# Attention extras added on the four 64x64 corners of the array instead of by full-array matmuls

## What was changed

The extras of s and t are now issued for the halves of the partitions separately, each matmul on a 64x64 corner of the array: s takes the two corners on the diagonal, t the two others. So the lower rows of a table of t land on the upper output partitions and the other way round, which is why the tables for t are stored with their halves swapped. The falloff is no longer dist times a diagonal slope table: it is computed in f32 by VectorE, rounded to bf16 for s and split in three bf16 parts for t. The score heads are unchanged.

```diff
             def alibi_tables():
-                full = [P, H, P]
-                dve.tensor_copy(const["dist"][:, :], const["dist32"][:, :])
+                full, few = [P, H, P], [P, HB, P]
+                first = HB * heads_of(0)
+                turned, left, parts3 = const["fall_turned"][:, 0, :, :], const["fall_turned"][:, 1, :, :], const["fall_parts"]
                 dve.tensor_tensor(const["falloff"][:, :, :], const["dist32"][:, :].unsqueeze(1).to_broadcast(full),
                                   const["neg_alpha"][:, :].unsqueeze(2).to_broadcast(full), ALU.mult)
-                for k in range(3):
-                    op = dve.tensor_tensor(const["slope"][:, k, :, :], const["ident16"][:, :].unsqueeze(1).to_broadcast(full),
-                                           const["alpha_parts"][:, k, :].unsqueeze(2).to_broadcast(full), ALU.mult)
-                op.then_inc(tables_ready, 1)
+                then(dve.tensor_tensor(turned, const["turned32"][:, :].unsqueeze(1).to_broadcast(few),
+                                       const["neg_alpha"][:, first:first + HB].unsqueeze(2).to_broadcast(few), ALU.mult))
+                dve.tensor_copy(const["fall16"][:, :, :], const["falloff"][:, :, :])
+                then(dve.tensor_copy(parts3[:, 0, :, :], turned))
+                then(dve.tensor_tensor(left, turned, parts3[:, 0, :, :], ALU.subtract))
+                then(dve.tensor_copy(parts3[:, 1, :, :], left))
+                dve.tensor_tensor(parts3[:, 2, :, :], left, parts3[:, 1, :, :], ALU.subtract).then_inc(tables_ready, 1)
...
             def scores(m, c, extra):
...
-                if extra == "alibi":
-                    pe.matmul(ps_s[:, c % 2, :], const["dist"][:, :], const["slope"][:, 0, HB * c:HB * (c + 1), :],
-                              start=True, stop=False, skip_group_check=True)
-                if extra == "causal":
-                    pe.matmul(ps_s[:, c % 2, :], const["ident16"][:, :], const["mask_qk"][:, :, :],
-                              start=True, stop=False, skip_group_check=True)
...
             def scores_t(n, c, extra):
...
-                blk = heads_of(c)
-                if extra == "alibi" and not falls_on_dve(n, c):
-                    for k in range(3):
-                        pe.matmul(ps_t[:, c % 2, :], const["dist"][:, :], const["slope"][:, k, HB * blk:HB * (blk + 1), :],
-                                  start=k == 0, stop=False, skip_group_check=True)
-                if extra == "causal":
-                    pe.matmul(ps_t[:, c % 2, :], const["ident16"][:, :], const["mask_kq"][:, :, :],
-                              start=True, stop=False, skip_group_check=True)
+
+            lower, upper = slice(0, HALF), slice(HALF, P)
+
+            def extra_s(c, extra, rows):
+                if extra is not None:
+                    table = const["fall16"][rows, HB * c:HB * (c + 1), :] if extra == "alibi" else const["mask_qk"][rows, :, :]
+                    pe.matmul(ps_s[rows, c % 2, :], const["ident16"][rows, rows], table,
+                              start=True, stop=False, tile_position=(rows.start, rows.start), skip_group_check=True)
+
+            def extra_t(c, table, rows, first):
+                out = lower if rows is upper else upper
+                pe.matmul(ps_t[out, c % 2, :], const["ident16"][rows, rows], table[rows, :, :],
+                          start=first, stop=False, tile_position=(rows.start, out.start), skip_group_check=True)
+
+            def extras(n, c, of_s, of_t):
+                tables = [const["mask_kq"]] if of_t == "causal" else []
+                if of_t == "alibi" and not falls_on_dve(n, c):
+                    tables = [const["fall_parts"][:, k, :, :] for k in range(3)]
+                for rows in (lower, upper):
+                    extra_s(c, of_s, rows)
+                    if tables:
+                        extra_t(c, tables[0], rows, True)
+                for table in tables[1:]:
+                    for rows in (lower, upper):
+                        extra_t(c, table, rows, False)
...
                         if seq_on(n):
                             scores_t(n, c, extra_n)
+                        extras(n, c, extra_m, extra_n)
```

More of the change, by code:

```diff
@@ L733, in setup_stage @@
         pos, neg, low = sb("pos", [P, H]), sb("neg", [P, H]), sb("low", [P, H])
-        rest = sb("rest", [P, H])
-        part, neg_alpha = const["alpha_parts"], const["neg_alpha"]
+        neg_alpha = const["neg_alpha"]
         landed, step, act_step, loaded = sem("landed"), sem("step"), sem("act_step"), sem("loaded")
@@ L788, in _ @@
             then(dve.scalar_tensor_tensor(out=neg_alpha[:, :], in0=pos[:, :], scalar=-1.0, in1=neg[:, :], op0=ALU.mult, op1=ALU.subtract))
[L789 to L792, removed]
             then(dve.tensor_copy(const["ident16"][:, :], const["ident"][:, :]))
@@ L1385, in decoder @@
                 hT = sb0("hT", [P, NSEQ * P])
-                const["dist"] = sb0("dist", [P, P], BF16)
-                const["slope"] = sb0("slope", [P, 3, H, P], BF16)
-                const["falloff"] = sb0("falloff", [P, H, P])
+                const["falloff"], const["fall16"] = sb0("falloff", [P, H, P]), sb0("fall16", [P, H, P], BF16)
+                const["fall_turned"], const["fall_parts"] = sb0("fall_turned", [P, 2, HB, P]), sb0("fall_parts", [P, 3, HB, P], BF16)
+                const["turned32"] = sb0("turned32", [P, P])
                 const["mask_qk"] = sb0("mask_qk", [P, HB, P], BF16)
@@ L1392, in decoder, with turned @@
                 const["mask_qk32"], const["mask_kq32"] = sb0("mask_qk32", [P, P]), sb0("mask_kq32", [P, P])
-                const["neg_alpha"], const["alpha_parts"] = sb0("neg_alpha", [P, H]), sb0("alpha_parts", [P, 3, H], BF16)
-                first = [(const["ident"][:, :], a["c_ident"]), (const["dist32"][:, :], a["c_dist"])] + loads[0]
-                later = [(const["mask_qk32"][:, :], a["c_mask"]), (const["mask_kq32"][:, :], a["c_mask_t"])] + loads[1] + loads[2] + loads[3]
+                const["neg_alpha"] = sb0("neg_alpha", [P, H])
+                def turned(tile, dram):
+                    return [(tile[0:HALF, :], dram[HALF:, :]), (tile[HALF:, :], dram[0:HALF, :])]
+                first = [(const["ident"][:, :], a["c_ident"]), (const["dist32"][:, :], a["c_dist"])] + turned(const["turned32"], a["c_dist"]) + loads[0]
+                later = [(const["mask_qk32"][:, :], a["c_mask"])] + turned(const["mask_kq32"], a["c_mask_t"]) + loads[1] + loads[2] + loads[3]
                 setup_stage(nc, const, a["L0_attn_decay_alpha"], first)
```

## What the kernel has to compute

```python
# part 0, falloff: alpha = softplus(decay_alpha), dist = |k - q|
logits = einsum('bhqd,bhkd->bhqk', q, k) / sqrt(8) - alpha[:, None, None] * dist
# part 1, causal
scores = where(tril, einsum('bhse,bhte->bhst', q, k) * scale, finfo.min)
# part 2, cross attention: no mask, keys and values from ctx
# in each part: softmax over the keys, times v, output projection
```

## The kernel as it stood

| | before |
|---|---|
| median of 3 runs | 1262.65 us |
| the profiled execution, its own time | 1263.71 us |
| its span in the trace | 1261.9 us |
| TensorE matmuls busy | 1011.7 us (80%) |
| VectorE busy | 798.4 us (63%) |
| ScalarE busy | 711.8 us (56%) |
| GpSimd busy | 624.8 us (50%) |
| granted TensorE clock, mean | 0.882 |
| falloff matmuls on s (128 instructions), on t (96), one of them | 389 ns, 379 ns, median |
| mask matmuls on s (128), on t (128), one of them | 389 ns, 379 ns, median |

### Profiler output for the unedited kernel

The page is one execution under the profiler, slowest core; times in us unless marked ns, Lnnn a source line. Parts: engine busy times, 40 slices in busy tenths (PEclk is TensorE's granted clock), DMA queues, the critical chain, the costliest instruction groups (busy, mean ns, idle before and its releaser), DMA issues. The chain is left out here.

```text
span 1261.9 us, 36623 instructions
## 1 busy us (share of the span) xinstructions
PE 1011.7 (80%) x12121; PEld 671.3 (53%) x12207; DVE 798.4 (63%) x2100; ACT 711.8 (56%) x1501; POOL 624.8 (50%) x724
## 2 busy tenths in 40 slices
PE   1699998999999999999553993799993532299996
PEld 0345554554445445555442992456552322199996
DVE  6488888875655557777552661677765646066664
ACT  3256655666665567777212992388772210189896
POOL 5534433443343234541255884655503177478786
PEclk9589999999999999999755996599997655599998
DMA  4422321232123234421451432333201272244353
GB/s 109 102 62 62 90 53 53 65 88 57 52 74 92 69 81 110 108 75 38 107 151 50 65 47 76 105 93 103 83 26 45 74 213 90 61 61 63 58 69 38
DMA packets 144938, 98.36 MB, mean 78 GB/s; under 512 B 22482, under 2 KB 141346, under 8 KB 144784
## 3 DMA queue, kind: packets, MB, share of 16 engines
q1 hardware_dynamic: 119824, 83.14, 24.4%
q0 software_dynamic: 19920, 11.36, 6.5%
q10 hardware_dynamic: 5040, 1.85, 0.6%
HBM read 27.64 MB, written 19.98 MB: 38 GB/s over the span
## 5 line engine op out<-in xcount | busy, mean ns | idle before, releaser
L349 DVE TENSOR_REDUCE attn_mx<-attn_ps_s 128x4 f32<-128x512 f32 x512 | 343.9, 685 | 145.5 <-PE attn_ps_s L554 143.9
L463 ACT ACTIVATE attn_pt<-attn_ps_t 128x512 f32<-128x512 f32 x512 | 302.6, 597 | 163.4 <-PE attn_ps_t L578 123.7
L554 PE MATMUL attn_ps_s<-kst,qst 62*128 62x128 bf16 x2048 | 208.4, 225 | 17.3 <-issue 4.5
L554 PEld LDWEIGHTS attn_ps_s<-kst,qst 62*128 62x128 bf16 x2048 | 118.3, 96 | 177.2 <-issue 122.8
L594 PE MATMUL attn_ps_o<-attn_pt,v 128*32 128x128 f32 x4096 | 204.8, 284 | 0.2
L578 PE MATMUL attn_ps_t<-qst,kst 64*128 64x128 bf16 x2048 | 202.7, 219 | 1.0 <-ACT attn_pt L463 1.0
L1139 ACT ACTIVATE ffn_hid<-ffn_ps_h,ffn_W 128x128 f32<-128x128 f32 x468 | 135.5, 368 | 45.1 <-PE ffn_ps_h L1083 35.0
L1020 POOL DMA_INDIRECT out<-ffn_yb,ffn_xb x78 | 122.8, 1574 | 41.7 <-issue 41.4
L273 POOL TENSOR_SCALAR attn_mneg<-attn_mx 128x32 f32<-128x32 f32 x64 | 18.9, 296 | 222.9 <-DVE attn_mx L349 222.9
L1083 PE MATMUL ffn_ps_h<-ffn_xT,ffn_w 128*128 128x128 f32 x936 | 127.4, 280 | 0.4 <-DVE ffn_w L1318 0.4
L1091 PE MATMUL ffn_ps_y<-ffn_w,ffn_hid 128*128 128x128 f32 x936 | 125.4, 277 | 1.0 <-ACT ffn_w L1142 0.9
(11 more groups left out here) (203 smaller groups left out, 1700.3 us busy)
## 6 DMA issues: line engine op xcount, KB each, us to landing
qst<-attn_qp SPq DMA_DIRECT2D x192, 128.0 KB, 2.4
kst<-attn_kp SPq DMA_DIRECT2D x192, 128.0 KB, 2.5
ffn_xb<-rows SPq DMA_DIRECT2D x117, 65.0 KB
ffn_W<-in_F_w SPq DMA_DIRECT2D x2, 2048.0 KB, 10.4
ffn_W<-in_F_w SPq DMA_DIRECT2D x16, 256.0 KB, 5.2
X<-in_x SPq DMA_DIRECT2D x8, 256.0 KB, 6.6
qst<-attn_mpT SPq DMA_DIRECT2D x128, 8.0 KB
attn_xn<-in_ctx SPq DMA_DIRECT2D x8, 256.0 KB, 2.9
```

What stands on the lines that cost most here:

```text
L349: dve.tensor_reduce(mx[:, m // 2 % 2, at:at + HB], ps_s[:, c % 2, :].rearrange("q (h k) -> q h k", h=HB), AX.X, ALU.max).then_inc(s_max, 1)
L463: nc.scalar.activation(pt[:, c, :], ps_t[:, c % 2, :], ACT.Exp).then_inc(p_ready, 1)
L554: op = pe.matmul(ps_s[:, c % 2, j * P:(j + 1) * P], qst[rows, slot, h, s * P:(s + 1) * P], kst[rows, slot, h, s * P:(s + 1) * P], start=ex ...
```

## Measured

Faster: a run takes 0.7% less time than it did.

The changed kernel took 1253.47 us (median of 6 runs, 1250.84 to 1258.07) against 1263.2 us for the kernel before (6 runs, 1260.14 to 1264.39): ratio 0.993, 95% interval 0.9906 to 0.9953. It is faster by 9.7 us, less than 1%; 25 us were forecast. The profiled execution took 1253.92 us, its span is 1252.1 us.

A forecast was written before the change was run, and what follows sets the result against it. TensorE was taken as the busiest engine in the first attention stage. Gains of 24 us (causal), 3 (falloff) and under 1 (setup), less 2 for lone s extras and about 1 for waits, gave about 25: 1238 us, range 1230 to 1259.

The forecast's parts named there:

- 112 causal banks times 0.21 us = 24 us: Causal part, 7 groups x 16 banks with both masks: two full-array streams become one, saving 24 us.
- a bubble of 0.08 us: Causal banks: extra gap at the switch from mask to head matmuls, 0.31 - 0.23 us.
- the unlikely case: Corners take turns and 256 banks with an s extra each gain a 0.08 us bubble: 1283 us; slower, chance 0.07.
- 3 us gained: Falloff part, 32 banks: t's first matmul hides beside that of s, 6.7 us of TensorE time; VectorE gives back perhaps half.
- The 2 us: Banks with an extra for s alone: one stream stays, as two corners with more weight loads; 2 us taken off, an estimate.
- under 1 us was forecast: Setup: loses four small operations, a gain under 1 us.
- The way to slower: Corners sharing rows or columns take turns, plus bubbles in 256 banks: 1283 us, or 1263 without bubbles; slower, chance 0.07.

## Looking back

### Why the prediction was right in its main mechanism and wrong in its size

A group has 16 steps; eight of them follow a full-array f32 operation (a projection or a set of transposes), the other eight do not. All group times are at full clock.

- **The main cause of the outcome.** Faster was forecast because the masks of s and t, two full-array streams of about 0.21 us, would become one stream of four corners. They did: in the causal part a step that follows no full-array f32 operation went from 1223 to 1026 ns, a group from 25.48 to 23.16 us, and with all extras put back on the full array the group was back at 25.49 us. The seven groups in which s and t are both causal gained 15.8 us in all. Of that 9.7 us were left, because the corners bring further changes of tile shape on TensorE at 0.107 us each, which kept this gain below the forecast and make up most of the falloff part's loss of 3.7 us, and because of pieces at the start and at the end that are told below.
- **The step that failed: 112 causal banks times 0.21 us = 24 us.** The term was mis-sized. It took every bank as worth one stream. Half of them, those behind a full-array f32 operation, gained only 0.09 us (from 1703 to 1611 ns, for one), for there the corners bring one more change of tile shape; the other half gained 0.198 us each. Full array to full array, the next weights are loaded under the running f32 matmul; from the full array to corners the load of 0.10 us is not hidden, it starts together with its matmul. With every extra cut into two full-array matmuls, twice the number of instructions in one shape cost 0.07 us a group instead of 8 x 0.107 = 0.86. With the 32-column matmuls issued between the full-array operation and the corners, so that in seven of the eight steps the corners no longer follow the full array directly but the changes are as many, all eight kept their length to 2 ns: it is the change of shape that costs, and not the pair of full array and corners. The Trainium skill, TensorEngine Tiling (Array Packing), Key Properties, states that changing the tiling mode drains TensorE. The runs here agree, with 0.107 us for one more change. The prediction had read a bubble of 0.08 us between the full mask and the heads, of about this size and also at a change of shape, but put it in the unlikely case and not in the sum.
- **The falloff part: 3 us gained less 2 us was forecast, 3.7 us were lost** (seven groups at full clock, 0.52 us each). The 2 us were an estimate for the lone extras of s, and that term was mis-sized as well. With one full-array matmul where s alone has an extra, and corners elsewhere, such a group took 24.57 us instead of 25.34: corners for a lone s bring the extra change and merge nothing, +0.77, which is 5.4 us in the seven groups. Where both have an extra the corners saved 0.47 a group, 3.3 us in the seven, about as forecast. VectorE, busy 21.86 of 25 us there, did not set the pace: the group became shorter with its work unchanged. The remaining 0.22 us a group is a side effect of the diff that the prediction overlooked: the extra of s is now issued behind TensorE's wait for the exponential that t needs, and with it moved ahead of that wait (all extras full) the group took 24.81 instead of 25.04. Behind the causal part stands one group in which t alone has an extra; its corners merge nothing either and cost another 0.9 us (22.72 instead of 21.80).
- **Setup: under 1 us was forecast, VectorE's first row maximum came 6.4 us earlier** (41.35 instead of 47.72). The prediction counted the four small operations and not the three of 2.2 us each that make the slope tables. With one of these three left in the old kernel the first row maximum came at 42.1 us instead of 47.7. A GpSimd operation on 128x4 elements lasted until VectorE's table operations had ended: 8.57 us before the change, 4.16 us with one slope operation, 2.43 us after the change, and 0.23 us elsewhere. In the changed kernel this operation also starts 1.1 us earlier (22.47 instead of 23.59), about what was forecast for the small operations; no run isolates them. The Trainium skill, SBUF — State Buffer, section "SBUF: two separate sides", names a port pair that VectorE and GpSimd hold exclusively for a whole instruction, also for a VectorE operation with two SBUF inputs against a GpSimd operation that reads SBUF. The 8.57, 4.16 and 2.43 us here fit it, but the GpSimd operation waited out four VectorE operations in a row before the change, and not one.
- **What came after was not forecast: 4.5 us given back.** This is apart from the start, where the first two groups, partly at half clock in both kernels, had given back 3.2 us of the 6.4. In the last group of the stage the lead shrank from 14.3 to 11.8 us: in the changed kernel's trace the granted clock fell from full to half (2.4 to 1.2 GHz) at 581.2 us for 3.4 us and again at 598.3, while the attention still ran, in the one before only at 616.1, after it. Of the lead 1.5 us go with the first fall (14.26 to 12.80) and 1.0 with the second. Then 2 us more went in the untouched stages. Why the clock falls earlier isn't settled. Corners are not needed for a fall inside the stage: with the old kernel and one slope operation it fell at 601.1 us while the attention ran to 605.5, and with all extras as two full-array matmuls of 256 columns at 602.6 while it ran to 606.3; with all extras whole on the full array it fell at 604.9, after the end of the stage at 602.9. Stretches of the kernel before and of the changed one show it (third number from the right):

```profile
600.00:616.00 16.00, 10.29 (x142) 6.72 (x140) 4.27 (x17) 6.81 (x12) 0.00 (x0) 1.00 0.01 1
616.00:640.00 24.00, 11.75 (x61) 10.93 (x61) 17.60 (x105) 2.53 (x5) 8.92 (x9) 0.50 1.01 259
```

```profile
581.00:585.00 4.00, 4.00 (x48) 2.39 (x45) 0.56 (x2) 1.57 (x4) 0.00 (x0) 0.57 0.03 8
585.00:598.00 13.00, 11.21 (x169) 6.97 (x161) 2.48 (x6) 7.91 (x15) 0.00 (x0) 1.00 0.01 1
598.00:620.00 22.00, 9.52 (x42) 8.56 (x43) 15.43 (x96) 2.38 (x5) 7.77 (x8) 0.51 0.68 164
```

- The sum by the traces, in the order of the start, the first two groups, the falloff, the causal part, the two groups behind it and the rest: 6.4 - 3.2 - 3.7 + 15.8 - 1.0 - 4.5 = 9.8 us, the difference of the spans.
- The way to slower did not come: corners on the same rows or columns don't take turns, all four start within 0.01 us, and the heads follow 0.34 us behind them, against 0.54 behind the first of the two full-array masks.

### What to carry to other kernels

Count the changes of tile shape on TensorE beside the columns streamed: in this kernel at full clock one more change cost 0.107 us, so packing pays where two operations merge and costs where one stands alone. With corners only where s and t both have an extra the kernel took 0.984 of the time before, instead of 0.993 (1243 us in 5 runs of another set than the 1253 us); 5.4 us of that difference stand in the times of seven groups, the rest was not taken apart. When a helper gathers instructions of two chains, see which wait each of them now stands behind.

### What the runs showed of the hardware that was not expected

- Four 64x64 matmuls of 512 columns on four corners of the array start within 0.01 us, and the next matmuls follow 0.34 us later, where two full-array ones took 0.54 us: they run as one stream, though two share each row half with different data.
- A GpSimd operation on four elements per partition took 0.23 us alone and 8.57 us beside four VectorE table operations in a row.
- The first group, with the same matmuls in two kernels (all extras full-array), took 24.2 us where the clock was at half from 34.6 to 65.3 us, and 17.1 us in the run where it was at half only from 34.8 to 45.1. The total of one profiled execution can be some 7 us off for this alone (the kernel with all extras full-array took 1253.8 us in its profiled run and 1260.0 in the median of 10); the kernel before spread over 1257.5 to 1272.45 us.
